# Four field copies per block in place of seven, and a new order for the last block of a recommendation tower

## The chip, the cores and the metric

One NeuronCore of a Trainium2 chip. The metric is the device time of one execution, in microseconds (us). TensorE (PE) multiplies matrices, VectorE (DVE) and ScalarE (ACT) work elementwise, GpSimd (POOL) issues the gathers, and SyncE (SP) issues the other DMAs. Each engine runs its own queue in order; semaphores tie the queues together.

## The reference

For 512 samples, 39 embedding rows of 16 numbers are gathered, and two layers of field interactions follow, then three dense layers:

```python
e = jnp.stack([tbl_0[ids[:, 0]], ..., tbl_38[ids[:, 38]]], axis=1)   # (512, 39, 16)
x0 = xk = e
for W in (W0, W1):                    # W0: 39*39 -> 128, W1: 39*128 -> 128
    Wr = W.reshape(39, xk.shape[1], 128)
    xk = jnp.einsum('bid,bjd,ijh->bhd', x0, xk, Wr)
    outs.append(xk)
z = jnp.sum(jnp.concatenate(outs, axis=1), axis=-1)       # (512, 256)
h = jnp.concatenate([z, dense_ctx], axis=1)               # (512, 272)
h = jnp.maximum(h @ W_top1 + b_top1, 0.0)                 # 512 wide
h = jnp.maximum(h @ W_top2 + b_top2, 0.0)                 # 256 wide
y = h @ W_top3
```

## The kernel before, in words

The batch is cut into 16 blocks (`BLOCKS`) of 32 samples; four blocks make a group, and there are 4 groups. A block has 512 columns (32 samples by 16 numbers). Block k goes through these steps:

- POOL gathers the block's rows with 9 indirect DMAs into one of three `gathered` buffers; in three blocks of four a tenth indirect DMA (`tenth`) fetches fields for four blocks at once, and SP moves its parts. `keep_pace` lets POOL wait for steps of earlier blocks.
- `split` on DVE cuts the numbers into three bf16 parts and transposes them into `turned`.
- First layer. All pairs of fields are formed as 6 tiles of 128 pairs. PE copies field rows to 128 partitions with a 0/1 matrix: one copy `first` and six copies `second`, in a ring of three PSUM banks `copies` (L718). ACT stores `first` (L583); DVE multiplies it with each `second` straight from PSUM (`product`, L506). ACT rounds each product to fp32r (`high`, L592), DVE takes the remainder (`low`, L514), and PE adds three matmuls per tile to `sums` (`tile`, L732 to L734). Squares of fields that no tile holds go through `squares` on ACT (L600, L602) and DVE (L520) and `sum_squares` on PE (L738).
- ACT stores `sums` as `x1` (`sums`, L608), PE transposes it (`x1`, L746), ACT and DVE split it into `turned_hi` (L616) and `turned_lo` (L545).
- Meanwhile `columns` (PE L700, ACT L573, DVE L528) lays the block's fields out, and SP spreads them into `diag` with 8 DMAs.
- Four `dot` steps (PE L757 to L759, three matmuls each) multiply `turned` by `diag`; ACT stores each (L626). `columns`, `x1` and `dot` share a ring of two PSUM banks `ring`; the PE step that takes a bank waits until the step two before it in `ring_order` is drained (`free_ring`).

After a group, `layer2` (39 matmuls, L768) contracts its dots with `W1` into the bank `tower`, and `tower` steps 0 to 3 run the dense layers: step 0 is ACT's copy `z2` (L631), step 1 the first dense layer (PE L781, L782), step 2 the second (L786). For groups 0 to 2 these are woven between the blocks that follow; the last group runs after its last dot, as its own code (L804 for the 39 matmuls). The dense context's share of the first dense layer is computed at the start for groups 0 to 2 (`h1_dense`) and added by DVE (`h1_sum`).

The order of every queue is written out by hand: `orders()` gives each step a place, 7 units per block, and sorts. In `TENSOR`, `SCALAR` and `VECTOR` stand the places of a block's steps, in `GROUP_TENSOR` and `GROUP_SCALAR` those of a group. Steps of blocks 13, 14 and 15 are interleaved at the end. A step is written below as name.block.number, as dot.13.1.

Of the kernel before, what the change touches and what calls it, by code (L numbers as in the profile page):

```python
# [23 lines left out]
GROUPS = BATCH // GROUP  # L24
COLS = BLOCK * DIM
# [7 lines left out]
LEFT = FIELDS * (FIELDS + 1) // 2 - TILES * P  # L33
# [6 lines left out]
def first_of_pair():  # L40

    return [p % FIELDS for p in range(P)]


def pair_tiles():

    first = first_of_pair()
    room = {i: TILES * first.count(i) for i in range(FIELDS)}  # L50
    partners = {i: [i] if i >= LEFT else [] for i in range(FIELDS)}
    need = {i: room[i] - len(partners[i]) for i in range(FIELDS)}
    open_fields = list(range(FIELDS))
    while open_fields:
        open_fields.sort(key=lambda i: (need[i], i))
        v = open_fields.pop(0)
        wins = need[v]
        for n, w in enumerate(open_fields):
            if n < wins:
                partners[v].append(w)  # L60
            else:
                partners[w].append(v)
                need[w] -= 1
        assert 0 <= wins <= len(open_fields)
    assert all(len(partners[i]) == room[i] for i in range(FIELDS))
    tiles = []
    for _ in range(TILES):
        tiles.append([partners[i].pop() for i in first])
    return tiles
# [7 lines left out]
def selections():  # L77


    sel = np.zeros((P, TILES + 1, P), np.float32)  # L80
    back = np.zeros((P, WIDE), np.float32)
    tiles = [first_of_pair(), *pair_tiles()]
    for n, fields in enumerate(tiles):
        for p, i in enumerate(fields):
            for part in range(3):
                sel[part_row(i, part), n, p] = 1
# [6 lines left out]
def pair_rows():  # L93


    first, none = first_of_pair(), FIELDS * FIELDS
    ij = np.full((TILES + 1, P), none)
    ji = np.full((TILES + 1, P), none)
    for t, second in enumerate(pair_tiles()):
        for p, (i, j) in enumerate(zip(first, second)):  # L100
            ij[t, p] = i * FIELDS + j
            if i != j:
                ji[t, p] = j * FIELDS + i


    for n in range(3):
        for i in range(LEFT):
            ij[TILES, FIELDS * n + i] = i * FIELDS + i
    return ij, ji
# [9 lines left out]
TENSOR = dict(first=-3.51, second=(-3.43, -3.32, -3.09, -2.19, -1.71, -0.56),  # L119
# [44 lines left out]
def build(nc, table, ids, w0_ij, w0_ji, w1, sel, back, ident, dense, wt1, bt1, wt2, bt2, wt3, out):  # L164
    ctx = ExitStack()
    with ctx:
# [503 lines left out]
        def _(pe):  # L670
# [33 lines left out]
            def copy_rows(what):  # L704
# [3 lines left out]
                if kind == "first":  # L708

                    pe.wait_ge(turned_ready, k + 1)  # L710
# [188 lines left out]
```

## Time and profile before

| | us |
|---|---|
| median of 3 runs | 248.63 (246.89 to 249.9) |
| the profiled execution | 249.48 |
| its span in the trace | 247.7 |
| mean granted TensorE clock of it | 0.97 of full |
| PE busy / DVE / ACT / POOL | 204.1 / 183.2 / 148.1 / 154.1 |

The trace starts at 0 and ends at 247.7; 1.8 us of the profiled execution lie around it. An engine's busy time is no measure of what bounds the kernel: POOL is finished at 204, the other engines work to the end.

### The profile page before, as it was taken

Reading aid. Unit: us, or ns where it says so; the run is one execution under the profiler, and the core shown is the slowest. Engines: PE = TensorE matmul, PEld = TensorE weight load, DVE = VectorE, ACT = ScalarE, POOL = GpSimd, SP = SyncE. Lnnn points to the kernel's source line nnn. Section 1 sums busy time; section 2 is a strip of 40 time slices with the busy share of each in tenths; the row PEclk is TensorE's granted clock in tenths of the full one; section 3 lists DMA queues with packets and bytes.
Section 4 is the critical chain, followed back from the end, with each engine's and each line's share of the span. In section 5 each row is a group of like instructions: output and inputs, shape, how many; then the busy total and the mean of one; then the engine's idle time right before and its main releaser. Section 6 shows DMA issues by size and latency. Waiting matters only on the chain.

```text
span 247.7 us, 3982 instructions
## 1 busy us (share of the span) xinstructions
PE 204.1 (82%) x1198; PEld 162.7 (66%) x1212; DVE 183.2 (74%) x340; ACT 148.1 (60%) x280; POOL 154.1 (62%) x161
## 2 busy tenths in 40 slices
PE   0277466594978498999998979999989799999796
PEld 0132334473755387888876768888757688888795
DVE  1487495886998796989798969888989697971201
ACT  2033445393968294959587839496968494965202
POOL 4877777777777777777777777777777770000000
PEclk9999979798899799999999999999999999999999
DMA  6402416162111111111111111110111110000000
GB/s 165 105 6 70 134 29 199 26 183 60 20 27 17 22 22 17 27 23 18 21 22 21 22 18 25 20 23 16 27 19 25 17 24 16 16 22 9 0 3 0
DMA packets 15592, 9.51 MB, mean 38 GB/s; under 512 B 7937, under 2 KB 14913, under 8 KB 15570
## 3 DMA queue, kind: packets, MB, share of 16 engines
q1 hardware_dynamic: 10578, 7.96, 11.8%
q0 software_dynamic: 4992, 1.29, 5.2%
q8 instruction: 10, 0.16, 0.3%
q14 instruction: 12, 0.10, 0.1%
HBM read 6.50 MB, written 0.00 MB: 26 GB/s over the span
## 4 chain that ended last, share of the span: by engine, by line
PE 45%; POOL 31%; issue 12%; DMA 5%; DVE 4%; ACT 1%; POOLq 0%
POOL gathered L414 29%; PE tower L768 8%; PE copies L718 6%; DMA gathered<-table,rows 5%; PE sums L734 4%; PE sums L732 4%; PE sums L733 4%; PE sums L804 4%; PE ring L757 3%; PE ring L759 2%; PE ring L758 2%; POOL tenth L414 2%; DVE turned L494 1%; PE ring L746 1%; PE tower L782 1%
## 5 line engine op out<-in xcount | busy, mean ns | idle before, releaser
L414 POOL DMA_INDIRECT gathered<-table,rows x144 | 142.3, 988 | 43.9 <-issue 39.9
L514 DVE TENSOR_TENSOR prod_lo<-prod,prod_hi 128x512 fp32r<-128x512 f32 x96 | 65.3, 694 | 2.8 <-ACT prod_hi L592 2.8
L506 DVE TENSOR_TENSOR prod<-first,copies 128x512 f32<-128x512 f32 x96 | 63.9, 680 | 2.7 <-ACT first L583 2.3
L592 ACT CAST prod_hi<-prod 128x512 fp32r<-128x512 f32 x96 | 58.2, 627 | 7.8 <-DVE prod L506 7.1
L718 PE MATMUL copies<-turned,sel_sb 128*128 128x512 bf16 x98 | 38.2, 434 | 25.7 <-DVE turned L494 25.4
L626 ACT COPY dots<-ring 128x320 f32<-128x320 f32 x62 | 42.7, 751 | 7.9 <-PE ring L759 6.8
L732 PE MATMUL sums<-prod_hi,w_hi 128*128 128x512 f32 x96 | 47.4, 494 | 0.1
L768 PE MATMUL tower<-dots,w_sb 128*128 128x128 f32 x234 | 38.9, 276 | 2.0 <-DVE turned L494 1.7
L768 PEld LDWEIGHTS tower<-dots,w_sb 128*128 128x128 f32 x234 | 36.9, 190 | 4.7 <-issue 0.8
L733 PE MATMUL sums<-prod_lo,w_hi 128*128 128x512 f32 x96 | 38.7, 403 | 0.0
L734 PE MATMUL sums<-prod_hi,w_lo 128*128 128x512 f32 x96 | 38.4, 400 | 0.0
L718 PEld LDWEIGHTS copies<-turned,sel_sb 128*128 128x128 bf16 x112 | 10.4, 102 | 40.2 <-DVE turned L494 30.6
L583 ACT COPY first<-copies 128x512 f32<-128x512 f32 x16 | 9.4, 586 | 45.6 <-remote 25.7
L757 PE MATMUL ring<-diag,turned_hi 128*128 128x320 f32 x64 | 26.6, 415 | 0.9 <-ACT dots L626 0.9
L476 DVE CAST parts<-gathered 128x160 bf16<-128x160 f32 x16 | 3.9, 244 | 23.9 <-DMA gathered<-table,rows 23.8
L734 PEld LDWEIGHTS sums<-prod_hi,w_lo 128*128 128x128 f32 x96 | 18.6, 194 | 4.4
L732 PEld LDWEIGHTS sums<-prod_hi,w_hi 128*128 128x128 f32 x96 | 19.2, 200 | 2.4 <-issue 1.1
L758 PE MATMUL ring<-diag,turned_hi 128*128 128x320 f32 x64 | 20.8, 324 | 0.0
L759 PE MATMUL ring<-diag,turned_lo 128*128 128x320 f32 x64 | 20.7, 324 | 0.0
L733 PEld LDWEIGHTS sums<-prod_lo,w_hi 128*128 128x128 f32 x96 | 19.0, 198 | 2.0
L757 PEld LDWEIGHTS ring<-diag,turned_hi 128*128 128x128 f32 x64 | 13.1, 205 | 4.8 <-issue 2.3
L545 DVE TENSOR_TENSOR turned_lo<-ring,turned_hi 128x512 fp32r<-128x512 f32 x16 | 10.8, 678 | 6.1 <-ACT turned_hi L616 6.0
(92 smaller groups left out, 256.3 us busy)
## 6 DMA issues: line engine op xcount, KB each, us to landing
diag<-columns SPq DMA_DIRECT2D x128, 20.0 KB
w_sb<-w SPq DMA_DIRECT2D x13, 192.0 KB
gathered<-table,rows POOLq DMA_INDIRECT x144
wt_sb<-wt SPq DMA_DIRECT2D x4, 256.0 KB, 3.2
sel_f<-sel SPq DMA_DIRECT2D x1, 448.0 KB, 3.2
w0a<-w_ij SPq DMA_DIRECT2D x1, 448.0 KB, 5.1
w0b<-w_ji SPq DMA_DIRECT2D x1, 448.0 KB, 6.1
tenth<-table,rows POOLq DMA_INDIRECT x12, 2.3
```

Of the source, the lines that this page charges most:

```text
L414: return pool.indirect_dma_start(to, None, table, bass.IndirectOffsetOnAxis(ap=rows[:, at:at + 1], axis=0))
L506: nc.vector.tensor_tensor(prod[:, m % NPROD, :], first[:, k % 2, :], copies[n % 3][:], ALU.mult)\
L514: nc.vector.tensor_tensor(prod_lo[:, m % NPART, :], prod[:, m % NPROD, :], prod_hi[:, m % NPART, :], ALU.subtract).then_inc(lo_ready, 1)
L592: nc.scalar.copy(prod_hi[:, m % NPART, :], prod[:, m % NPROD, :]).then_inc(hi_ready, 1)
L626: nc.scalar.copy(dots_at(k, s), dots_of(n)).then_inc(ring_drained, 1)
L718: pe.matmul(copies[n % 3][:], sel_sb[:, e, :], turned[:, k % NTURN, :], start=True, stop=True).then_inc(copied, 1)
L732: pe.matmul(to, w0_hi[:, t, :], hi, start=(t == 0), stop=False)
L733: pe.matmul(to, w0_hi[:, t, :], lo, start=False, stop=False)
L734: pe.matmul(to, w0_lo[:, t, :], hi, start=False, stop=(t == TILES - 1)).then_inc(tile_used, 1)
L757: pe.matmul(to, hi, columns_hi, start=True, stop=False)
L758: pe.matmul(to, hi, columns_lo, start=False, stop=False)
L768: mm = pe.matmul(tower[:, 0:GROUP], w1_sb[:, i, :], dots[:, g % 2, i, :], start=(i == 0), stop=(i == FIELDS - 1))
```

## The change: four copies, and a hand-written end

**Four copies.** Each partition now gets four fields instead of seven roles: PE makes four copies per block (`copy`), and the six products are the six pairs of them, `PAIRS` = (0,1), (0,2), (0,3), (1,2), (1,3), (2,3). `quads()` and `ordered_quads()` choose the fields so that each pair of fields occurs; pairs that occur twice get a zero weight. ACT stores copies 0, 2 and 1 (`lead`, `third`, `second`) instead of `first` alone. Products 0, 2, 4 and 5 read one input from PSUM; products 1 and 3 read both inputs from SBUF. The squares of all 39 fields now come from copy 0, and DVE's step for them is a scalar_tensor_tensor on 128 partitions with two SBUF inputs instead of a tensor_tensor on 64. One small DMA (`lows`) is added; `sel` is smaller (4 matrices instead of 7).

**The last block.** `columns` and tiles of block 15 stand earlier, its squares too; the four dots of block 14 leave the ordinary order. After the last tile a hand-written end follows: dot.14.0, x1 of block 15 in two halves over the two `ring` banks, then the other dots of 14 and those of 15, eight dots in four banks (three `copies` and `sums[0]`). Group 2's `layer2` runs at 4.0 matmuls per unit instead of 2.72, its tower steps stand earlier, and its dense context is four matmuls of its own in tower.2.1; those of group 3 follow the last dot.

```diff
-TENSOR = dict(first=-3.51, second=(-3.43, -3.32, -3.09, -2.19, -1.71, -0.56),
+TENSOR = dict(copy=(-3.51, -3.43, -3.32, -3.09),
-SCALAR = dict(first=-2.73, high=(-1.73, -1.71, -0.8, -0.66, 4.2, 4.84), squares=2.8, sums=6.9, columns=0.41,
+SCALAR = dict(lead=-2.73, third=-2.72, second=-0.9, high=(-1.73, -1.71, -0.8, -0.66, 4.2, 4.84), squares=2.8, sums=6.9, columns=0.41,
...
-                dict(layer2=6.49, rate=2.72, tower=(22.71, 30.79)))
-GROUP_SCALAR = ((23.33, 26.23, 29.15, 32.32), (22.1, 26.57, 28.3, 32.76), (21.63, 26.88, 34.6))
+                dict(layer2=6.49, rate=4.0, tower=(18.0, 23.6)))
+GROUP_SCALAR = ((23.33, 26.23, 29.15, 32.32), (22.1, 26.57, 28.3, 32.76), (16.4, 20.7, 26.0))
...
+LAST_TENSOR = dict(columns=-3.4, tile=(0.0, 1.0, 2.0, 3.0, 3.6, 4.0), sum_squares=3.8)
+LAST_SCALAR = dict(columns=-2.7, high=(-1.73, -1.71, -0.8, -0.66, 0.2, 0.6), squares=-0.6)
+LAST_VECTOR = dict(columns=-4.13, low=(-2.36, -1.86, -1.18, -0.66, -0.1, 0.1), squares=0.0)
+TURNED = dict(tensor=8.68, scalar=8.0, vector=7.5)
...
             def product(k, t):
-                n = copy_no["second", k, t]
-                dve.wait_ge(first_ready, k + 1)
-                dve.wait_ge(copied, n + 1)
+                left, right = PAIRS[t]
+                n = copy_no["copy", k, right]
+                dve.wait_ge(stored_ready[left], k + 1)
+                if t in FROM_BANK:
+                    dve.wait_ge(copied, n + 1)
+                    other = copies[n % 3][:]
+                else:
+                    dve.wait_ge(stored_ready[right], k + 1)
+                    other = stored_copy[:, right, k % 2, :]
...
-                half = square_parts[64:P, k % 2, :]
-                nc.vector.tensor_tensor(half, square[64:P, k % 2, :], half, ALU.subtract).then_inc(square_ready, 1)
+                of = square_parts[:, k % 2, :]
+                nc.vector.scalar_tensor_tensor(of, of, lows_sb[:, 1:2], square[:, k % 2, :], ALU.mult, ALU.add)\
+                    .then_inc(square_ready, 1)
...
+            pe.wait_ge(prod_ready, TILES * BLOCKS)
+            pe.wait_ge(sums_stored, LAST)
+            pe.wait_ge(ring_drained, len(ring_order))
+            pe.wait_ge(ring_low, len(low_no))
+            pe.wait_ge(diag_in[1 - BUFFER], 16 * SUB * ((LAST - 1) // 2 + 1))
+            end_dot(LAST - 1, 0)
+            end_turn(0)
+            end_turn(1)
+            for s in range(1, SUBS):
+                end_dot(LAST - 1, s)
+            pe.wait_ge(diag_in[BUFFER], 16 * SUB * (LAST // 2 + 1))
+            pe.wait_ge(end_low, 1)
+            pe.wait_ge(end_by_dve, 1)
+            end_dot(LAST, 0)
+            pe.wait_ge(end_by_dve, 2)
+            end_dot(LAST, 1)
+            pe.wait_ge(end_low, 2)
+            pe.wait_ge(end_by_act, 1)
+            end_dot(LAST, 2)
+            pe.wait_ge(end_by_dve, 3)
+            end_dot(LAST, 3)
...
+            end_dense(0)
+            end_dense(1)
+            pe.wait_ge(end_by_act, 2)
+            end_dense(2)
+            pe.wait_ge(end_by_dve, 4)
+            end_dense(3)
```

How the queues stand, at the places that matter. A row is line, operation, output<-inputs, size, and the count where it repeats. First ACT, from the storing of block 13's x1 to the first stored copy of block 15. Before:

```order
L608 COPY x1<-sums1 128x512
L573 CAST columns<-ring0 128x4x39
L600 ACTIVATE square<-first 128x512
L602 CAST square_parts<-square 128x512
L616 CAST turned_hi<-ring1 128x512
L592 CAST prod_hi<-prod 128x512
L583 COPY first<-copies0 128x512
```

And now:

```order
L679 COPY x1<-sums1 128x512
L640 CAST columns<-ring0 128x4x39
L702 COPY z2<-tower 128x128
L671 ACTIVATE square<-stored_copy 128x512
L673 CAST square_parts<-square 128x512
L687 CAST turned_hi<-ring1 128x512
L663 CAST prod_hi<-prod 128x512
L654 COPY stored_copy<-copies0 128x512
```

The copy z2 of group 2, which before stood one block later (ahead of squares.15), stands ahead of squares.14, x1.13, high.14.4 and the first stored copy of block 15.

PE, from the copies of block 15 to tile.14.4. Before:

```order
L718 MATMUL copies1<-turned,sel_sb 128x512
L718 MATMUL copies2<-turned,sel_sb 128x512
L757 MATMUL ring0<-diag,turned_hi 128x320
L758 MATMUL ring0<-diag,turned_hi 128x320
L759 MATMUL ring0<-diag,turned_lo 128x320
L768 MATMUL tower<-dots,w1_sb 128x128
L757 MATMUL ring1<-diag,turned_hi 128x320
L758 MATMUL ring1<-diag,turned_hi 128x320
L759 MATMUL ring1<-diag,turned_lo 128x320
L718 MATMUL copies0<-turned,sel_sb 128x512
L732 MATMUL sums0<-prod_hi,w0_hi 128x512
```

And now:

```order
L811 MATMUL copies1<-turned,sel_sb 128x512
L794 MATMUL ring0<-back_sb,turned 128x40 x4
L811 MATMUL copies2<-turned,sel_sb 128x512
L850 MATMUL ring1<-diag,turned_hi 128x320
L851 MATMUL ring1<-diag,turned_hi 128x320
L852 MATMUL ring1<-diag,turned_lo 128x320
L850 MATMUL ring0<-diag,turned_hi 128x320
L851 MATMUL ring0<-diag,turned_hi 128x320
L852 MATMUL ring0<-diag,turned_lo 128x320
L811 MATMUL copies0<-turned,sel_sb 128x512
L825 MATMUL sums0<-prod_hi,w0_hi 128x512
```

columns.15 stands ahead of the third copy and takes ring0, so that dot.13.1, the second of the dots, takes the bank of columns.15 and not that of an x1 step.

ACT, from the last stored copy of block 15 to the last two `high`. Now:

```order
L654 COPY stored_copy<-copies1 128x512
L663 CAST prod_hi<-prod 128x512 x2
L671 ACTIVATE square<-stored_copy 128x512
L673 CAST square_parts<-square 128x512
L708 ACTIVATE h1<-tower,bt1_sb 128x128 x4
L679 COPY x1<-sums0 128x512
L663 CAST prod_hi<-prod 128x512 x2
```

Before, x1<-sums0 of block 14 stood right behind the first of these pairs of prod_hi; now squares.15 and the four activations of tower.2.1 are ahead of it.

## Rows read from the trace of the kernel before

**Rows 1.** The page's chain that ended last: shares of the span by line

```profile
POOL gathered L414 29%; PE tower L768 8%; PE copies L718 6%; DMA gathered<-table,rows 5%; PE sums L734 4%; PE sums L732 4%; PE sums L733 4%; PE sums L804 4%; PE ring L757 3%; PE ring L759 2%; PE ring L758 2%; POOL tenth L414 2%; DVE turned L494 1%; PE ring L746 1%; PE tower L782 1%
```

**Rows 2.** The chain in order of time, from 195 us: start us, us, what

```profile
195.84 0.65 DVE turned L494
...
203.24 0.10 PE ring L700 x4
...
206.72 0.22 PE tower L768 x2
...
211.19 0.23 PE copies L718
...
217.66 0.44 PE ring L746 x4
...
221.28 0.15 PE ring L757
...
224.58 0.23 PE sums L734
224.81 0.86 PE copies L800 x6
225.67 0.22 PE sums L800 x2
...
226.48 1.79 PE tower L786 x16
...
230.77 0.70 DVE dots L555
...
231.61 8.95 PE sums L804 x78
```

**Rows 3.** Busy time by stretch: us, then busy (count) of PE, PEld, DVE, ACT, POOL, PE clock, DMA share, GB/s

```profile
196.80:224.80 28.00, 27.95 (x182) 24.37 (x182) 22.29 (x40) 21.38 (x39) 5.73 (x6) 1.00 0.10 20
```

**Rows 4.** Timeline of ACT, 203 to 223 us: start us, us, operation, [idle before it <- releaser]

```profile
203.91 0.64 ACT L600 ACTIVATE square<-first 128x512 f32<-128x512 f32 x1
...
206.75 0.59 ACT L616 CAST turned_hi<-ring 128x512 fp32r<-128x512 f32 x1 [1.55 <-PE ring L746]
...
209.47 0.58 ACT L583 COPY first<-copies 128x512 f32<-128x512 f32 x1 [1.62 <-remote]
...
215.54 0.58 ACT L608 COPY x<-sums 128x512 f32<-128x512 f32 x1
...
216.30 0.27 ACT L631 COPY z<-tower 128x128 f32<-128x128 f32 x1
...
218.62 1.14 ACT L592 CAST prod_hi<-prod 128x512 fp32r<-128x512 f32 x2
...
221.75 1.30 ACT L626 COPY dots<-ring 128x320 f32<-128x320 f32 x2 [2.00 <-PE ring L759]
```

**Rows 5.** Timeline of DVE, 206 to 212 us

```profile
206.45 0.24 DVE L476 CAST parts<-gathered 128x160 bf16<-128x160 f32 x1 [1.32 <-DMA gathered<-table,rows]
...
210.35 1.28 DVE L506 TENSOR_TENSOR prod<-first,copies 128x512 f32<-128x512 f32 x2
```

**Rows 6.** Timeline of DVE and of POOL, one stretched gather and the next

```profile
60.67 0.69 DVE L520 TENSOR_TENSOR square_parts<-square,square_parts 64x512 fp32r<-64x512 f32 x1
...
60.90 1.28 POOL L414 DMA_INDIRECT gathered<-table,rows  x1 [0.30 <-issue]
62.48 0.94 POOL L414 DMA_INDIRECT gathered<-table,rows  x1 [0.30 <-issue]
```

**Rows 7.** The page's groups: busy us, mean ns | idle before it, releaser

```profile
L414 POOL DMA_INDIRECT gathered<-table,rows x144 | 142.3, 988 | 43.9 <-issue 39.9
...
L476 DVE CAST parts<-gathered 128x160 bf16<-128x160 f32 x16 | 3.9, 244 | 23.9 <-DMA gathered<-table,rows 23.8
```

**Rows 8.** PE's wait for block 3's transposed parts, and the stretch behind it

```profile
59.81 0.38 PE L718 MATMUL copies<-turned,sel_sb 128*128 128x512 bf16 x1 [3.49 <-DVE turned L494]
...
60.00:63.00 3.00, 3.00 (x11) 2.51 (x10) 2.94 (x6) 2.62 (x5) 2.39 (x3) 0.52 0.21 41
```

More of the change, by code:

```diff
@@ L37, with quads, ordered_quads, place @@
 MOVE = 2
[L40 to L69, printed above, removed]
+def quads():
+    ring, rest = 36, 3
+    found = []
+    for g in range(ring):
+        found.append([g, (g + 1) % ring, (g + 5) % ring, ring + g % rest])
+        found.append([g, (g + 2) % ring, (g + 10) % ring, (g + 17) % ring])
+        found.append([g, (g + 3) % ring, (g + 14) % ring, (g + 23) % ring])
+    for r in range(6):
+        a, b, c = ([r + 6 * n, r + 6 * n + 18] for n in range(3))
+        found.extend([a + b, a + c, b + c])
+    found.append([ring, ring + 1, ring + 2, 0])
+    found.append([0, 1, 2, 3])
+    assert len(found) == P
+    return found
+def ordered_quads():
+    rows = quads()
+    owner = [None] * P
+    def place(field, seen):
+        for p, row in enumerate(rows):
+            if field in row and p not in seen:
+                seen.add(p)
+                if owner[p] is None or place(owner[p], seen):
+                    owner[p] = field
+                    return True
+        return False
+    for _ in range(SQUARES):
+        for field in range(FIELDS):
+            assert place(field, set())
+    ordered = []
+    for field, row in zip(owner, rows):
+        lead = row[0] if field is None else field
+        ordered.append([lead] + [i for i in row if i != lead])
+    roles = [owner[:p].count(field) if field is not None else SQUARES for p, field in enumerate(owner)]
+    return ordered, roles
 def part_row(field, part):
@@ L150, in orders @@
                 else:
[L151 to L152 removed]
+                    items.extend((STEPS * k + step, (name, k, n)) for n, step in enumerate(steps))
     for g in range(GROUPS - 1):
@@ L295, in build @@
         last_y = sem("last_y")
-        copy_order = [x for x in pe_order if x[0] in ("first", "second")]
+        copy_order = [x for x in pe_order if x[0] == "copy"]
         copy_no = {what: n for n, what in enumerate(copy_order)}
@@ L810, in _ @@
             for what in pe_order:
-                if what[0] in ("first", "second"):
+                if what[0] == "copy":
                     copy_rows(what)
-                elif what[0] == "last_dense":
-                    last_dense()
                 else:
```

225 lines of the change are left out of this document (149 added, 76 removed).

## The prediction

> **What bounds the kernel now.** I read the chain that ended last first. It names POOL for 29% of the span and PE lines for most of the rest [rows 1]: up to about 195 us the gathers set the pace, and the chain then goes through DVE's transpose of block 14 [rows 2] into PE and never leaves it until block 15's last tile ends at 224.81. The busy time by stretch confirms it: PE is busy 27.95 of the 28.00 us from 196.8 to 224.8, DVE 22.3, ACT 21.4 [rows 3]. The reader is to see that block 15's gathered rows arrive at 206.45 [rows 5], while PE still works off a backlog. From 224.81 a chain of handovers (dense matmuls, x1, two halves of turned, four dots in two banks) leads to the 39 matmuls of the last second layer at 231.61, 6.80 us later [rows 2]; what follows them, up to 247.7, the change leaves nearly as it is. So three things count: when gathers deliver, when tile.15.5 ends, and the stretch from there to the 39 matmuls.
>
> **Prices on PE**, as the chain has them [rows 2]: 0.22 per second-layer or dense matmul (a pair of records), 0.23 per copy or 512-column matmul, so 0.70 per tile, 0.44 per dot (three of 0.15), 0.44 per x1, 1.79 for tower step 2, 0.10 for columns, 1.08 for four dense-context matmuls of 16 rows (0.86 and 0.22; their handover included). On ACT and DVE instructions of 512 columns follow each other faster than they last: two prod_hi take 1.14, one ends 0.62 after its start, so one step is 0.52; two dots of 0.75 take 1.30, step 0.55 [rows 4]; two products take 1.28, step 0.60 [rows 5].
>
> **If PE's own work alone counted.** Up to tile.15.5 the change takes from PE six copies (1.38), four dots of block 14 (1.76) and five second-layer matmuls that the higher rate moves ahead of copy.14.0, into the wait for turned.14 (1.10). It adds tower.2.2, which stood after x1.15 (1.79), and four dense matmuls in tower.2.1 (0.88). Net -1.57: the last tile would end at 223.24. This holds only where PE waits for nobody, and three waits are added.
>
> **Wait 1, ACT for the second layer.** Now z2 stands ahead of squares.14, x1.13, high.14.4 and the first stored copy of block 15. From copy.14.0's end at 196.76 to the last second-layer matmul of group 2 PE has: 3 copies 0.69, 23 second-layer matmuls 5.06, four dots 1.76, four tiles 2.80, sum_squares 0.23, columns 0.10, x1.13 0.44. Sum 11.08, so 207.84. (The same sum for the order before, with 6 copies' worth 1.38 and 15 such matmuls, gives 206.77 where the chain has 206.94 [rows 2]: good to 0.2.) In the profile ACT did squares.14 at 203.91 and x1.13 at 206.75 [rows 4], so ACT now idles from about 204.8 to 207.9. Then, in steps a little under the durations except where one step reads the other: z2 0.16, square 0.68, its rounding 0.53, turned_hi 0.49, high 0.52: x1.13 at 209.3 (before 206.75), the first stored copy at 210.3 (before 209.47), the third copy 210.8, columns.15 211.3, high.14.5 211.4. DVE waits for turned_hi: turned_lo.13 at 209.9, low.14.4 210.5, squares.14 211.2, product.15.0 211.9 (before 210.35 [rows 5]), columns.15 212.5, done at 212.85.
>
> **Wait 2, PE for columns.15.** PE reaches the copies of block 15 at 209.2 and dot.13.0 at 210.6 (turned_lo.13). dot.13.1 needs the bank of columns.15, which DVE frees at 212.85. Queued behind it on PE are the fourth copy, tile.14.4, the whole tower.2.1 (12 matmuls, 2.64) and the other dots: dot.13.1 ends at 213.3, tile.14.4 at 214.2, tower.2.1 at 216.9, dot.13.2 at 217.3, dot.13.3 at 217.75, then sum_squares and tiles 14.5, 15.0, 15.1 (2.33): 220.1.
>
> **Wait 3, PE for x1.14.** ACT can store dot.13.2 at 217.35, dot.13.3 at 217.9, the second copy at 218.45, high.15.2 at 218.95; high.15.3 waits for product.15.3, which waits for that second copy (219.05 on DVE), so 219.75. Then squares.15 (1.21), four activations of tower.2.1 (4 by 0.27, as the 128-column z2 [rows 4]), and only then sums.14: start 222.5, done 223.1 (before it started at 215.54 [rows 4]). PE, at x1.14 since 220.1, stands 3.0 us. From 223.1: x1.14 0.44, tile.15.2 0.70, tower.2.2 1.79, three tiles 2.10, sum_squares 0.23: the last tile ends at 228.4, 3.6 later than before. low.15.5 would be there at 225.7, so DVE is not last.
>
> **The new end.** From the last tile: dot.14.0 covers the first x1 half's copy (about 0.37, between 0.27 for 128 columns and 0.58 for 512 [rows 4]); two transposes per half (0.44 in all), three dots of 14, four of 15, a few hundredths of waits: 8 by 0.44 + 0.44 + 0.1 = 4.1. turned_hi and turned_lo by halves run under the dots of 14: the last half is ready about 1.8 after the last tile, its first user comes at 2.3. DVE's dots of 0.70 [rows 2] at a step of 0.65 and ACT's keep up, since four banks are in turn. The dense matmuls stand after the dots, not before: 1.08. Sum 5.1, against 6.80. So the 39 matmuls start at 233.5 instead of 231.6: **+1.9** for the tail.
>
> **The gathers.** Steady blocks stay with POOL: the gather instructions wait for nothing but 0.30 of issue [rows 6, 7], DVE idles 23.8 us over 15 blocks for gathers [rows 7], 1.6 a block. What the copies add there has this cover: two stored copies on ACT (2 by 0.49; ACT has 6.6 of 28 us free [rows 3]), product 3's wait for the second copy, which stands behind two dots on ACT (about 0.8 on DVE); PE gets lighter by 0.7. But the gather stream itself can be stretched. A gather takes 0.94, and where DVE is in an instruction with two SBUF inputs as it starts, more: the squares step 60.67 to 61.36 and the gather from 60.90 took 1.28 [rows 6]. That is DVE's end less about 0.12. Products from PSUM show no such effect. Per block there are 7 such instructions (six prod_lo, one square); the mean gather is 988 ns, which is 142.3 - 144 by 0.94 = 6.9 us of stretch [rows 7], 0.062 per such instruction. Products 1 and 3 become two-SBUF: 2 by 15 blocks before the last gather by 0.062 = **+1.8**. Bounds: 0, if their places, which follow the landing of the gathers, never meet a start; 3.9, if they fall at random (chance 0.55 by a mean rest of 0.24 each). I take 1.8, measured on their neighbours. It shifts everything behind it one for one, as block 14's arrival starts PE's backlog.
>
> The Trainium skill ("SBUF — State Buffer", "Who interferes with whom") says that a DVE instruction with two SBUF inputs contends with a GpSimd instruction that reads SBUF. By this rule, the trace agrees: the 1.28 us gather. The rule by itself has an exclusive lock and no frequency, so it leaves the sum at anything between the two bounds.
>
> The squares step as scalar_tensor_tensor is not in the trace. Its neighbour with two SBUF inputs of 512 elements lasted 0.69 [rows 6], and I take that, so nothing. Nor is there a reason for less. The smaller `sel` and the extra DMA lie at the start, under the first gathers.
>
> **The sum.** 1.9 + 1.8 = 3.7. The profiled execution would go from 249.48 to 253.2; it lay 0.85 above the median, and from the median of 248.63 I forecast **252.3 us**.
>
> **Rivals.**
>
> *PE's work decides (not slower).* If ACT and DVE have more room than my walk gives, through an earlier z2 and dot.13.1 not held, the last tile ends at 223.24 and the 39 matmuls start at 228.3: -3.3, or 245.3, with no stretch of gathers. For it: PE has 27.95 of 28.00 busy [rows 3]. Against it: ACT, in order, cannot do squares.14 before the second layer is over, and this alone costs product.15.0 1.5 us. It decides once waits 2 and 3 together are below 1.6 us. Chance 0.13.
>
> *Half of it.* The three waits cost about the 1.7 us that the new end gives back plus the 1.57 of lighter work, the gathers stretch by up to 2: 248 to 251. Chance 0.27.
>
> *The clock falls.* Behind a wait of PE of 3.49 the granted clock was 0.52 for 3 us, the lower level of 1.2 GHz [rows 8]; behind 1.69 (the wait for turned.14) it stayed at 1.00, 2.4 GHz [rows 3]. Wait 3 is 3.0 us, between the two. If it falls for 3 us, half of the work that fits in them at 1.00 is left over: +1.5, so 253.8. Chance 0.15.
>
> *The squares step takes twice as long.* With 1.38 instead of 0.69 it delays product.15.0 by 0.7 and takes nearly all that is left of DVE's 1.6 per block (0.8 for product 3, 0.7 here): 252.3 + 0.7 = 253.0, and up to 1 more where single blocks have less room. Chance 0.10. The Trainium skill ("Vector Engine (DVE) Microarchitecture Reference", "Points that are easy to get wrong") says that this form with two non-bf16 SBUF sources halves throughput; no run here shows it yet.
>
> *As forecast,* 251.2 to 253.5: chance 0.35.
>
> **How the numbers follow.** A measurement of this kernel tells about 1% (2.5 us) from no change; the three runs spread by 3.0. Faster needs under 246.1: the first rival, 0.13. Within 1%, up to 251.1: the second rival, 0.27, and the edge of the forecast, 0.05: 0.32. Slower: the rest, 0.55. For the range I leave out half of the first rival and the far end of the clock with full stretch: 246.6 to 255.3.
>
> **What would show it.** Wait 1: in the trace of after, ACT's z2 of group 2 at about 208 to 210 with over 2 us of idle ahead, waiting for PE. Wait 2: dot.13.1 on PE waiting for DVE's columns step. Wait 3: x1.14 on PE behind 2 to 4 us of idle, released by ACT's copy to x1. New end: 5.1 from the last tile to the first of the 39 matmuls. Gathers: a mean over 988 ns, about 1000, and the last gather starting 1.8 later than 203.3. Squares: 0.69 each. I am wrong if PE shows no idle of over 1 us between 209 and 225, or if DVE's idle for gathers has vanished, in which case the steady blocks have a new bound.

## The result: 12.8 us slower, where 3.7 was forecast

The changed kernel took 262.1 us in the median of 10 runs (259.5 to 266.3), the kernel before 249.3 (246.9 to 251.5): ratio 1.048 [1.043, 1.053]. (A ratio leaves out runs that are over 1.5% above the fastest of their kernel, three of these ten, one or none of most others and two of e10's four; a median does not, so the medians alone would give 1.051.) The direction was forecast, the size was not. The profiled execution was the fastest of all: 257.61 us, its span 255.8, so 4.4 above the 253.2 of the forecast's own sum; the other half of the miss lies between this run and the median. Each execution lists its mean granted TensorE clock. Of all twelve of after the five slowest (262.4 to 266.3 us) have 0.923 to 0.941 and the profiled one 0.967, so a lower clock goes with the slowest. The two runs at the median itself (261.8 and 262.35 us) have 0.954, which profiles below have with a fallen clock in the end (e1) and without one (e9, 0.953).

The chain of after in order of time shows the last blocks (start us, us, what):

```profile
214.90 0.39 PE ring L850
...
216.52 0.41 PE tower L875 x2
216.94 0.42 PE tower L876 x2
217.35 0.22 PE tower L877 x2
...
221.22 0.48 ACT dots L697
...
222.32 0.65 ACT stored_copy L654
...
223.00 0.70 DVE prod L561
...
224.25 0.63 ACT square L671
...
225.43 0.72 ACT h L708 x3
...
226.56 0.48 ACT x L679
...
227.09 0.76 PE ring L839 x4
...
229.13 2.70 PE tower L881 x16
...
234.16 0.15 PE copies L909
```

In before the chain never left PE from 196 to 224.81 [rows 2]. Now it goes from 221.2 to 227.1 through ACT and DVE: two dots, the second copy, product.15.3 that waits for it, a high, squares.15, four activations, and only then x1<-sums, just as the walk for Wait 3 had it. The three waits stand in the timeline of PE; the bracket gives the idle time ahead of the row and what ended it:

```profile
212.81 0.38 PE L850 MATMUL ring<-diag,turned_hi 128*128 128x320 f32 x1 [0.68 <-DVE turned_lo L601]
214.90 0.39 PE L850 MATMUL ring<-diag,turned_hi 128*128 128x320 f32 x1 [1.42 <-DVE columns L584]
...
227.09 0.76 PE L839 MATMUL ring<-ident_f,x 128*128 128x128 f32 x4 [3.20 <-ACT x L679]
```

Their sources stand in the timelines of ACT and DVE. On ACT z2 waits for the second layer, and the dots wait for PE, which is in tower.2.1. DVE waits for turned_hi, and product.15.0 starts at 213.84, where before had it at 210.35 [rows 5]; product.15.3 waits for the second copy.

```profile
210.01 0.27 ACT L702 COPY z<-tower 128x128 f32<-128x128 f32 x1 [3.31 <-PE tower L861]
...
221.22 1.32 ACT L697 COPY dots<-ring 128x320 f32<-128x320 f32 x2 [3.90 <-PE ring L852]
```

```profile
211.98 0.69 DVE L601 TENSOR_TENSOR turned_lo<-ring,turned_hi 128x512 fp32r<-128x512 f32 x1 [2.27 <-ACT turned_hi L687]
...
213.18 0.75 DVE L575 SCALAR_TENSOR_TENSOR square_parts<-square_parts,lows_sb,square 128x512 fp32r<-128x512 f32 x1
213.84 0.68 DVE L561 TENSOR_TENSOR prod<-stored_copy,copies 128x512 f32<-128x512 f32 x1
...
223.00 0.69 DVE L561 TENSOR_TENSOR prod<-stored_copy 128x512 f32<-128x512 f32 x1 [4.87 <-ACT stored_copy L654]
```

Behind the third wait the clock fell to its lower level (0.50, 1.2 GHz). Where [rows 3] had 1.00 throughout, the stretches of after have (us, busy of PE, PEld, DVE, ACT, POOL, clock, DMA share, GB/s):

```profile
224.00:226.00 2.00, 0.00 (x0) 0.00 (x0) 2.00 (x4) 1.97 (x6) 0.00 (x0) 1.00 0.12 31
226.00:228.00 2.00, 0.91 (x5) 0.89 (x6) 0.50 (x2) 2.00 (x7) 0.00 (x0) 0.88 0.12 31
228.00:230.00 2.00, 2.00 (x9) 1.73 (x8) 2.00 (x4) 0.56 (x2) 0.00 (x0) 0.50 0.01 4
230.00:232.00 2.00, 2.00 (x14) 1.95 (x14) 0.14 (x1) 0.13 (x1) 0.00 (x0) 0.77 0.00 0
```

The page's groups that answer to [rows 7]: the gathers have 2.0 us more, and a group is new, the products from SBUF waiting for a stored copy. Of its 13.3 us of idle time 4.87 are one wait in block 15, so the other blocks have 0.56 each, where 0.8 was forecast. DVE's idle for gathers fell only from 23.8 to 23.1.

```profile
L463 POOL DMA_INDIRECT gathered<-table,rows x144 | 144.3, 1002 | 43.9 <-issue 41.4
...
L561 DVE TENSOR_TENSOR prod<-stored_copy 128x512 f32<-128x512 f32 x32 | 22.0, 687 | 13.3 <-ACT stored_copy L654 13.3
...
L525 DVE CAST parts<-gathered 128x160 bf16<-128x160 f32 x16 | 4.1, 254 | 23.1 <-DMA gathered<-table,rows 23.1
```

### The profile page after: what moved, and what is told of

Same layout as the page of the kernel before. It is cut to its first block and busy times, and to the rows that moved or that the text cites. A ratio compares the mean times of both kernels' runs of the same rounds, so it can differ in the third digit from the quotient of the medians.

```text
span 255.8 us, 3964 instructions
## 1 busy us (share of the span) xinstructions
PE 200.4 (78%) x1159; PEld 160.4 (63%) x1172; DVE 183.7 (72%) x343; ACT 159.5 (62%) x314; POOL 156.1 (61%) x161
## 5 line engine op out<-in xcount | busy, mean ns | idle before, releaser
L463 POOL DMA_INDIRECT gathered<-table,rows x144 | 144.3, 1002 | 43.9 <-issue 41.4
L654 ACT COPY stored_copy<-copies 128x512 f32<-128x512 f32 x48 | 27.8, 605 | 45.8 <-remote 29.7
L561 DVE TENSOR_TENSOR prod<-stored_copy,copies 128x512 f32<-128x512 f32 x64 | 43.4, 678 | 1.3 <-ACT stored_copy L654 1.3
L811 PE MATMUL copies<-turned,sel_sb 128*128 128x512 bf16 x51 | 18.6, 438 | 29.6 <-DVE turned L543 29.3
L697 ACT COPY dots<-ring 128x320 f32<-128x320 f32 x56 | 37.5, 768 | 6.1 <-PE ring L852 6.0
L861 PE MATMUL tower<-dots,w_sb 128*128 128x128 f32 x234 | 36.5, 277 | 1.0 <-DVE turned L543 0.5
L861 PEld LDWEIGHTS tower<-dots,w_sb 128*128 128x128 f32 x234 | 34.0, 190 | 3.9 <-issue 0.9
L561 DVE TENSOR_TENSOR prod<-stored_copy 128x512 f32<-128x512 f32 x32 | 22.0, 687 | 13.3 <-ACT stored_copy L654 13.3
L811 PEld LDWEIGHTS copies<-turned,sel_sb 128*128 128x128 bf16 x64 | 5.3, 102 | 38.3 <-DVE turned L543 33.0
L850 PE MATMUL ring<-diag,turned_hi 128*128 128x320 f32 x56 | 22.3, 398 | 3.4 <-DVE columns L584 1.4
L525 DVE CAST parts<-gathered 128x160 bf16<-128x160 f32 x16 | 4.1, 254 | 23.1 <-DMA gathered<-table,rows 23.1
L851 PE MATMUL ring<-diag,turned_hi 128*128 128x320 f32 x56 | 18.4, 329 | 0.0
L852 PE MATMUL ring<-diag,turned_lo 128*128 128x320 f32 x56 | 18.3, 327 | 0.0
```

The source lines that it names most:

```text
L463: return pool.indirect_dma_start(to, None, table, bass.IndirectOffsetOnAxis(ap=rows[:, at:at + 1], axis=0))
L561: nc.vector.tensor_tensor(prod[:, m % NPROD, :], stored_copy[:, left, k % 2, :], other, ALU.mult)\
L654: nc.scalar.copy(stored_copy[:, c, k % 2, :], copies[n % 3][:]).then_inc(stored_ready[c], 1)
L697: nc.scalar.copy(dots_at(k, s), dots_of(n)).then_inc(ring_drained, 1)
L811: pe.matmul(copies[n % 3][:], sel_sb[:, c, :], turned[:, k % NTURN, :], start=True, stop=True).then_inc(copied, 1)
L850: pe.matmul(to, hi, columns_hi, start=True, stop=False)
```

## The experiments

Two numbers of each profile divide the time: the **arrival**, when DVE's split of block 15 starts ([rows 5] for before), and the **tail** from there to the first of the 39 matmuls. PE's backlog starts with block 14, so the last column has the stretch from the split of block 14 to the same matmul; where the two differ, as in e1 and e8, the last is the better measure. Ratios are to the kernel before in the same series of runs; e1 to e4 ran together, as did e5 to e8, e9 to e12 and e13 to e16. Arrival and tail are of one execution each: the same kernel before has 206.45 in one and 205.34 in another.

| kernel | copies | ratio, 95% | arrival | tail | from block 14 |
|---|---|---|---|---|---|
| before | 7 | 1 | 206.45 | 25.16 | 37.33 |
| after | 4 | 1.0479 [1.0431, 1.0526] | 207.68 | 32.02 | 43.57 |
| e1 z2 later | 4 | 1.0357 [1.0285, 1.043] | 211.45 | 30.74 | 43.53 |
| e2 columns later | 4 | 1.029 [1.0213, 1.0367] | 210.93 | 29.34 | 41.87 |
| e3 x1 first | 4 | 1.0373 [1.0288, 1.0458] | 211.43 | 29.83 | 42.41 |
| e4 all three | 4 | 1.0146 [1.01, 1.0193] | 211.49 | 25.68 | 38.18 |
| e5 copies alone | 4 | 1.0155 [1.0068, 1.0242] | 209.29 | 24.18 | 36.41 |
| e6 products from the bank | 4 | 1.0429 [1.0334, 1.0524] | 208.14 | 34.81 | 46.53 |
| e7 third wait filled | 4 | 1.0389 [1.03, 1.0478] | 209.07 | 34.47 | 46.45 |
| e8 context summed by DVE | 4 | 1.0406 [1.0314, 1.0497] | 208.67 | 31.47 | 43.99 |
| e9 all waits filled | 4 | 1.0367 [1.0315, 1.042] | 209.03 | 30.40 | 41.93 |
| e10 end alone | 7 | 1.0152 [1.0076, 1.0229] | 204.61 | 30.25 | 42.03 |
| e11 end alone, no waits | 7 | 1.0044 [0.9991, 1.0096] | 204.89 | 27.12 | 38.90 |
| e12 copies alone, bank | 4 | 1.009 [1.0032, 1.0149] | 208.14 | 24.21 | 36.43 |
| e13 best end | 7 | 0.9964 [0.9927, 1.0001] | 205.55 | 23.99 | 36.08 |
| e16 before again | 7 | one run, 247.93 us | 205.34 | 24.66 | 37.27 |
| e17 best with four | 4 | 1.0046 [1.001, 1.0082] | 208.01 | 24.05 | 35.88 |

**e1 to e4: the three waits.** The places of steps on the last block, one wait each, then all.

```diff
 e1
-GROUP_SCALAR = (..., (16.4, 20.7, 26.0))
+GROUP_SCALAR = (..., (18.9, 20.7, 26.0))
 e2
-LAST_TENSOR = dict(columns=-3.4, ...   LAST_SCALAR = dict(columns=-2.7, ...   LAST_VECTOR = dict(columns=-4.13, ...
+LAST_TENSOR = dict(columns=-1.9, ...   LAST_SCALAR = dict(columns=-0.93, ...  LAST_VECTOR = dict(columns=-1.8, ...
 e3
-LAST_SCALAR = dict(... squares=-0.6)   GROUP_SCALAR = (..., (16.4, 20.7, 26.0))
+LAST_SCALAR = dict(... squares=-0.05)  GROUP_SCALAR = (..., (16.4, 20.97, 26.0))
```

> The changed kernel, but ACT's copy z2 of group 2 stands behind high.14.5 instead of ahead of squares.14. Theory A (three waits in series make the tail): ACT no longer idles 3.3 us for the second layer, x1.13 is stored at about 208.5 to 209 instead of 211.4, product.15.0 starts 1.5 us sooner than 213.84, and PE's waits at dot.13.0 (0.68) and dot.13.1 (1.42) shrink by 1.5 together; the span falls by about 1.5 us, ratio to the kernel before about 1.04. Rival B (PE is held at x1.14 whatever comes before): PE's idle there grows by as much, and the span stays within 0.5 us.

> The changed kernel, but the columns step of block 15 stands behind dot.13.3 on PE, behind the store of dot.13.3 on ACT and behind low.15.1 on DVE. Theory A: dot.13.1 no longer waits for DVE's columns step, PE's 1.42 us of idle ahead of it go, everything behind it on PE and ACT comes 1.4 us sooner, ratio about 1.042. Rival B: no change, since the wait at x1.14 takes it up, or the late columns make the spread into diag late and the dots of block 15 wait for it (then slower than 1.048).

> The changed kernel, but ACT stores block 14's sums right behind high.15.3, ahead of squares.15 and the four activations of tower.2.1. Theory A: sums.14 at about 224.3 instead of 226.44, PE's wait at x1.14 falls from 3.2 to about 1 us, TensorE's clock doesn't fall behind it (1.00 in 226 to 232 instead of 0.50 to 0.88), tower.2.2 takes 1.8 instead of 2.7 us but waits about 1 us for the activations; the last tile ends 2.5 to 3 us sooner, ratio about 1.035. Rival B (the clock decides): more than 4 us, because most runs have more than one such fall.

> The changed kernel with all three moves: z2 behind high.14.5, columns of block 15 behind dot.13.3, sums.14 behind high.15.3. Theory A (the three waits are most of the loss): the last tile ends 5 to 6 us sooner than 234.0, near 228.5, the clock stays at 1.00 through the tail, and the ratio is 1.015 to 1.025; what is left is the stretched gathers (2 us) and the long tower.2.1. Rival B (the copies are what costs): ratio still over 1.035.

By the ratios each wait alone gives 1 to 2% back (the intervals of e1 and e2 lie below that of after, that of e3 meets it), and all together 3.3%: the waits carry most of the loss. In its one profile e1 gains nothing from block 14 on (43.53 against 43.57): x1.14 waits 3.20 as in after, and the clock is at 0.50 from 228 to 234. e3 missed its expectation too. x1.14 waits only 0.98 and tower.2.2 another 0.87, but the clock fell behind these two:

```profile
228.00:230.00 2.00, 1.13 (x7) 0.65 (x6) 0.80 (x2) 1.97 (x7) 0.00 (x0) 0.93 0.12 31
230.00:232.00 2.00, 2.00 (x10) 2.00 (x11) 1.70 (x3) 1.28 (x3) 0.00 (x0) 0.50 0.06 14
```

With e4 PE waits only 0.45, 0.36 and 0.87, and its clock stays at 1.00; tower.2.2, 2.70 in the chain of after, is back near the 1.79 of [rows 2]:

```profile
225.07 0.66 PE L839 MATMUL ring<-ident_f,x 128*128 128x128 f32 x4 [0.36 <-ACT x L679]
...
227.30 2.05 PE L881 MATMUL tower<-h,wt_sb 128*128 128x128 f32 x16 [0.87 <-ACT h L708]
229.10 0.48 PE L825 MATMUL sums<-prod_hi,w_hi 128*128 128x512 f32 x1
```

(From 227.30 to 229.10 are 1.80 for tower.2.2; 2.05 is until its modelled end.) What is left is 1.5%; its stretch from block 14 is 0.85 longer than that of before, the rest is in the arrival.

**e5, e12: the copies alone.** Four copies, products and squares of after on the order and the end of before. In e12 products 1 and 3 read their second input from PSUM:

```diff
-                    other = stored_copy[:, right, k % 2, :]
+                    other = copies[n % 3][:]
...
+                    elif of == 2:
+                        pe.wait_ge(prod_ready, TILES * was + 4)
+                        pe.wait_ge(stored_ready[of], was + 1)
```

> The kernel before with the four copies alone (stored copies on ACT, products 1 and 3 from SBUF, the squares step as scalar_tensor_tensor); the order of the last block, group 2 and the end stay as before. Theory A (the reordered end is what costs, and the copies cost the stretched gathers): gathers' mean about 1002 ns as in the changed kernel, last gather 1.5 to 2.5 us later than 203.3, PE's backlog 1.4 us lighter, so the span between -0.5 and +2 us and the ratio 1.00 to 1.01. Rival B (the copies carry most of the loss, by product 3's wait and DVE's lost slack): ratio over 1.02.

> The four copies alone on the kernel before, its end untouched, but products 1 and 3 read their second input from the PSUM bank and not from SBUF (the bank of the third copy is held until product 3 is over). Theory A (the copies cost 1.0155 because DVE instructions with two SBUF inputs stretch the gathers): gathers back to about 990 to 1000 ns and a ratio of 1.003 to 1.01. Theory B (they cost through the two more stored copies on ACT and product 3's wait for one of them): the ratio stays at 1.012 to 1.018 whatever the gathers do, since product 3 here still waits for copy 1.

Copies alone cost 1.0155, from the bank 1.009; the intervals overlap. In both the stretch from block 14 is 0.9 shorter than in before (36.4 against 37.3), and the arrival is later: by 3.95 and 2.8 against e16, by 2.8 and 1.7 against before. So the copies cost by the arrival alone.

**e6, e8: two suspects of after.** e6 is e12's edit on after. e8 gives group 2's dense context back to DVE, as before had it:

```diff
-SUMMED = GROUPS - 2
+SUMMED = GROUPS - 1
-GROUP_VECTOR = (23.59, 23.68)
+GROUP_VECTOR = (23.59, 23.68, 20.87)
```

> The changed kernel, but products 1 and 3 read their second input from the PSUM bank (after ACT's copy of it is done, and the bank is held until product 3), so they are no longer instructions with two SBUF inputs. Theory A (such instructions hold up gathers): the sum of the gathers' busy time falls from 144.3 to about 142.3 us, the last gather starts about 2 us sooner than 205.0, ratio about 1.04. Rival B (the stretch depends only on where the squares and prod_lo steps fall): gather time unchanged within 0.5 us and the ratio within 0.003 of 1.048.

> The changed kernel, but group 2's dense context is added by DVE from h1_dense as before, so tower.2.1 has 8 matmuls on PE instead of 12, and ACT's part is one activation of 512 columns instead of four of 128. Theory A (the mixed matmuls of 16 and 128 rows are dear: 4.05 us for 12, where 8 take 1.76): dot.13.2 comes 2.2 us sooner, sums.14 about 2 us sooner, ratio 1.035 to 1.042. Rival B: DVE's addition (0.69 us) and the handover PE to DVE to ACT eat it, ratio unchanged within 0.003.

Neither can be told from after. For e6 the gathers' busy time stayed too (144.2 us, where 142.3 was expected). For e8 the chain shows a saving:

```profile
217.67 0.43 PE tower L876 x2
218.09 0.26 PE tower L877 x2
218.36 0.22 PE tower L876 x2
```

Eight matmuls of tower.2.1 run from 217.67 to 219.70, twelve in after from 216.52 to 220.74, so 2.2 less. Three things take it back, counted from block 14's split. The clock was at 0.50 behind the two small waits, so tower.2.1 starts 1.1 later than in after. Then ACT waits for DVE's new step, and x1.14, which waited 3.20, waits 4.01:

```profile
225.74 0.63 ACT L705 ACTIVATE h<-h 128x512 f32<-128x512 f32 x1 [1.26 <-DVE h L592]
```

That takes 0.9 more, and x1.14 starts only 0.2 sooner. Behind it the clock is low for longer than in after, which costs 0.65 up to the last tile. A step ahead of a wait that another queue sets can give its saving to the wait, and here the clock took more of it than the wait did.

**e7, e9: the clock.** Matmuls with a weight of zeros keep PE busy where it would wait; e7 has twelve ahead of x1.14, e9 also three and six ahead of the first two dots of 13.

```diff
+            def keep_awake(b, times):
+                for _ in range(times):
+                    pe.matmul(sums[b][:], zero_w[:], w0_hi[:, 0:4, :]..., start=False, stop=False)
...
             def turn_x1(k):
+                if k == BLOCKS - 2:
+                    keep_awake(BUFFER, 12)
                 pe.wait_ge(sums_stored, k + 1)
...
             def dot(k, s):
+                if k == BLOCKS - 3 and s < 2:
+                    keep_awake(1 - BUFFER, (3, 6)[s])
```

> The changed kernel with 12 more matmuls of 512 columns and zero weights, added to the open sums of block 15 in PE's wait for x1.14 (2.8 us of work, 3.2 us of wait). Theory A (the fall of the clock behind that wait costs time): clock 1.00 in 226 to 232 us, tower.2.2 in 1.8 us instead of 2.7 and x1.14 and tile.15.2 at full speed, the last tile 1.3 to 1.6 us sooner, ratio about 1.042. Rival B: the clock doesn't matter there (ratio unchanged), or the added work delays x1.14 (slower).

> The kernel after, with PE kept busy through all three waits: matmuls of 512 columns with a weight of zeros, three ahead of dot.13.0, six ahead of dot.13.1, twelve ahead of x1.14, that add zeros to a bank of sums. Nothing of the result changes, and the three releases come when they came. Theory A (the clock has a part of its own: the profiled run of the kernel with only the third wait filled still fell to 0.50 from 216 to 226, behind the two small waits): no slice below 0.95 between 200 us and the end, and a ratio to before of 1.02 to 1.03 instead of the 1.048 of after. Theory B (only the idle time counts, the clock is a detail): 1.040 to 1.048.

In e7's profile, the slowest of its four runs, the two small waits (0.68 and 1.41) are the same as in after, and here the clock fell behind them. First e7, then e9, where nothing of this was left:

```profile
206.00:214.00 8.00, 7.35 (x54) 5.83 (x53) 5.76 (x13) 4.41 (x10) 1.14 (x2) 1.00 0.08 16
214.00:222.00 8.00, 6.57 (x23) 4.62 (x23) 5.12 (x9) 3.64 (x8) 0.00 (x0) 0.69 0.04 11
222.00:230.00 8.00, 8.00 (x31) 6.84 (x32) 1.51 (x3) 3.18 (x6) 0.00 (x0) 0.67 0.03 8
230.00:238.00 8.00, 7.76 (x45) 6.50 (x44) 4.14 (x7) 4.66 (x12) 0.00 (x0) 1.00 0.06 14
```

```profile
206.00:214.00 8.00, 8.00 (x57) 6.45 (x55) 5.61 (x13) 4.41 (x10) 1.23 (x2) 1.00 0.07 16
214.00:222.00 8.00, 7.98 (x42) 5.88 (x42) 5.23 (x10) 3.81 (x8) 0.00 (x0) 1.00 0.04 11
222.00:230.00 8.00, 7.52 (x40) 6.18 (x40) 4.13 (x7) 7.08 (x15) 0.00 (x0) 1.00 0.08 21
230.00:238.00 8.00, 7.98 (x52) 6.96 (x51) 4.63 (x9) 3.42 (x8) 0.00 (x0) 1.00 0.00 1
```

e6 fell in the same place (0.61 from 214 to 222, 0.53 from 222 to 230), and its tail is 2.8 longer than after's, though x1.14 waited 1.65 instead of 3.20. With the waits filled and no release brought forward, e9's four runs lie within 257.4 to 258.2, where after's timed runs spread from 259.5 to 266.3, and the ratio falls from 1.048 to 1.037 with intervals that don't meet (the two were timed in different series, each against its own runs of before). I put that 1.1%, 2.8 us, down to the clock, apart from the idle time itself. By the medians alone it would be 1.3%. e9's expectation of 1.02 to 1.03 was too much.

**e10, e11, e13: the end alone.** Seven copies, first of all with the whole new end as after has it (e10), then with the three places of e4 (e11), then also with e8's edit and tower.2.2 behind tile.15.3 (e13):

```diff
 e10, on after
-TENSOR = dict(copy=(-3.51, -3.43, -3.32, -3.09),
+TENSOR = dict(first=-3.51, second=(-3.43, -3.32, -3.09, -2.19, -1.71, -0.56),
...
 e13, on e11
-                dict(layer2=6.49, rate=4.0, tower=(18.0, 23.6)))
+                dict(layer2=6.49, rate=4.0, tower=(18.0, 24.05)))
```

> The seven copies, products and squares of before, with the whole new end and its order as after has them. Theory A (copies and end add up: the copies alone gave 1.0155): the end alone gives about 1.03, with the same three waits in the trace, and gathers of about 990 ns. Theory B (the end hurts only because the stored copies stand in ACT's queue and make product 3 wait): under 1.015. PE has three copies per block more, 0.7 us, so the last tile would be a little later than that sum.

> As the kernel with the end alone, but with the three places moved that took the waits away with four copies (z2 of group 2 behind high.14.4, columns of block 15 behind the dots of 13, x1 of 14 stored ahead of squares and of the tower's activations). Theory A (the new end without its waits is neutral or a small gain, and what is left of 1.0146 with four copies is the copies' own price of 1.0155): 0.995 to 1.005. If PE's lighter tail is worth what was forecast (1.7 us at the end), 0.993, which would be a version ahead of before. Theory B (the new end costs by itself, by the four dense matmuls and a late tower step): 1.01 to 1.02.

> Seven copies as before, the new end without its three waits, and two more places: group 2's dense context comes from the start again and is added by DVE (no 16-row matmuls in tower.2.1, which with the other eight took 4.05 us where eight alone took 1.99), and tower.2.2 stands behind tile.15.3, where its activations are over (its wait was 0.84). Theory A (PE sets this stretch once it waits for nobody): up to 2.9 us less than the kernel with the end alone and no waits (1.0044), so 0.993 to 0.998. Theory B (what PE gains there goes into a wait for low.15.4 and low.15.5, since DVE and the arrival of block 15 come next): 1.000 to 1.005.

e10's four times go with their mean clock: 252.2 and 252.8 us at 0.98 and 0.96, 256.6 and 257.0 at 0.94. The first two are 3.8 us over the mean of before (the ratio of 1.0152); the other two are 4.3 slower still, which I put down to a fall of the clock, not shown by a trace (only the run of 252.8 has a profile, and its end is at 1.00). The waits (0.69 and 1.59 ahead of the dots, 1.67 ahead of x1.14) are two thirds of the end's price: without them it is 1.0044 (the intervals overlap a little). With the dense matmuls gone too and tower.2.2 later it is 0.9964, just short of a gain that can be told from none. e13's profile has no wait over 0.51 us from the copies of block 15 on:

```profile
214.98 0.25 PE L760 MATMUL ring<-back_sb,turned 128*128 128x40 bf16 x4 [0.24 <-ACT dots L664]
...
220.35 2.05 PE L848 MATMUL tower<-h,wt_sb 128*128 128x128 f32 x16 [0.51 <-ACT h L672]
```

**e14 to e16: what the copies cost by.** These kernels issue one gather per block less, from block 3 on, e14 on before and e15 on e5; that part of the computation is left out (the wait for the rows is lowered to match). e16 is the kernel before once more.

```diff
                 for q in range(OWN):
                     keep_pace(k, q + 1)
-                    gather(gathered[:, k % NGATHER, q, :], OWN * k + q).then_inc(block_in[k % NGATHER], 16)
+                    if k < NGATHER or q < OWN - 1:
+                        gather(gathered[:, k % NGATHER, q, :], OWN * k + q).then_inc(block_in[k % NGATHER], 16)
```

> The kernel before without the ninth gather of each block from block 3 on, so that part of the computation is left out (those fields keep the values of an earlier block). POOL has 1.24 us less to do per block. Measure for e15: if gathers set the pace of the steady blocks, block 15's rows arrive up to 16 us earlier, less what PE, DVE and the tiles that POOL waits for then take. Expected 236 to 245 us.

> The four copies alone on the kernel before, and likewise without the ninth gather of each block from block 3 on. Theory A (the copies cost 1.0155 only through stretched gathers, which now have room): equal to e14 within 0.5%. Theory B (they cost through ACT's two more stored copies per block and product 3's wait for one of them, which delay the blocks themselves): slower than e14 by 1.5% or more, since nothing hides that now. Theory C (PE sets the pace once the gathers don't, and four copies take 0.7 us per block from PE): faster than e14 by 1 to 3%.

> The kernel before, unchanged, for the profile beside the others of this chip. Theory A (the mean of a gather depends on the kernel and its places, not on the chip): 980 to 990 ns, and prod_lo of DVE ends ten or so stretched gathers. Theory B (chips differ): 1000 ns or more.

Both take 237.8 us, ratios 0.9591 and 0.9601: once POOL has more room, four copies cost nothing in sum, though ACT stores two more per block. The profiles divide this sum: block 15 arrives 1.3 later in e15 (195.17 against 193.89), its 131 gathers being 1.1 us longer in all, and the tail is 1.7 shorter (24.90 against 26.56). So in these two PE's lighter work counts in the tail and not in the steady blocks, and the 1.5% that four copies cost with all gathers fits the gathers. The pages of e5, e11, e16 and e4, one row each (busy us, mean ns):

```profile
L436 POOL DMA_INDIRECT gathered<-table,rows x144 | 145.5, 1011 | 43.9 <-issue 41.1
```

```profile
L441 POOL DMA_INDIRECT gathered<-table,rows x144 | 141.0, 979 | 43.9 <-issue 41.8
```

```profile
L414 POOL DMA_INDIRECT gathered<-table,rows x144 | 140.5, 976 | 43.9 <-issue 39.3
```

```profile
L463 POOL DMA_INDIRECT gathered<-table,rows x144 | 148.2, 1029 | 43.9 <-issue 42.1
```

Five profiles with seven copies and all gathers have 976 to 988, twelve with four have 1000 to 1029. Not all of this is the kernel: e1 to e4 differ from after only in the last blocks, and have 1025 to 1029 where after has 1002. Within one series, e9 to e12, it is 979 and 981 with seven copies, 1003 and 1012 with four. Which instructions do it can be counted in the timelines: a stretched gather (over 0.99 us) ends about 0.82 after the DVE instruction that it met, as in e4, POOL and then DVE:

```profile
83.35 1.47 POOL L463 DMA_INDIRECT gathered<-table,rows  x1 [0.30 <-issue]
```

```profile
83.33 0.67 DVE L569 TENSOR_TENSOR prod_lo<-prod,prod_hi 128x512 fp32r<-128x512 f32 x1
```

Sums of what goes beyond 0.94, by that instruction (count of gathers, `tenth` among them):

| kernel | prod_lo | products 1, 3 | squares |
|---|---|---|---|
| before | 3.0 (10) | none | 1.8 (11) |
| e16 before again | 2.7 (12) | none | 0.8 (7) |
| after | 6.1 (16) | 1.0 (3) | 0.2 (1) |
| e5 copies alone | 7.2 (18) | 1.7 (7) | none |
| e12 from the bank | 7.1 (18) | none | 0.3 (1) |
| e4 | 9.7 (23) | 1.4 (5) | 0.3 (1) |

The two new two-SBUF products take 1.0 to 1.7, near the 1.8 of the forecast, and the squares give about 1 back. The rest is the old prod_lo: it meets the start of a gather 16 to 23 times where it was 10 to 12, for 0.4 us each where it was 0.2 to 0.3. That the DVE steps around it moved is the likely reason; no run tests it.

**e17: all that helped, with four copies.** The edits of e4, e6, e8 and e13 together, on after.

> The kernel after with all that helped: the three waits gone, group 2's dense context from the start, tower.2.2 behind tile.15.3, products 1 and 3 from the bank. Theory A (four copies cost by stretched gathers, of which the bank gives back a quarter; the end is worth what it was with seven copies, 0.9964): 1.003 to 1.01, and the last tile behind block 15's split by as long as with seven copies or 0.7 less. Theory B (in this end PE's 0.7 us per block count at last): 0.995 to 1.002.

1.0046: its tail (24.05) equals e13's with seven copies (23.99), and its arrival is 2.5 later. So four copies gain nothing in the best order that was tried; from block 14 on the two are 35.88 and 36.08.

## Why the prediction was wrong, step by step

Measured from block 14's split (194.28 before, 196.13 after), forecast and profiled run of after:

| | forecast | after |
|---|---|---|
| z2 of group 2 on ACT | 13.6 | 13.9 |
| product.15.0 on DVE | 17.6 | 17.7 |
| dot.13.1 on PE | 18.6 | 18.8 |
| end of tower.2.1 | 22.6 | 24.6 |
| x1.14 on PE | 28.8 | 31.0 |
| end of the last tile | 34.1 | 38.0 |
| first of the 39 matmuls | 39.2 | 43.6 |

- **Gathers, +1.8: right by luck in the profiled run** (+1.85 in the arrival of block 14), too small elsewhere. The number is the difference of two single executions, and e16, the same kernel as before, has block 14 another 1.55 sooner; copies alone cost 1.0155, 3.9 us (e5). The step that failed here is "measured on their neighbours": it counted the new instructions only, and held the old ones' meetings with gathers fixed. It also took all 6.9 us of stretch for the prod_lo and the squares, which have 4.8 of it; by its own rule that gives 1.3. That the upper bound of 3.9 is nearer is luck too, since it was for products 1 and 3, and these have 1.0 to 1.7.
- **Waits 1 and 2: right**, with their sources, to 0.3 us.
- **The first step that failed: "the whole tower.2.1 (12 matmuls, 2.64)".** It took 4.22 in the chain (four times 0.41, 0.42, 0.22). The four 16-row matmuls in a row had 0.27 each [rows 2]; in turn with 128-row ones they take 0.41, and the 128-row one behind them 0.42 instead of 0.22. That is +1.6 at x1.14, since ACT's walk to x1<-sums starts from the dots behind tower.2.1, and e8's tower.2.1 took 2.03 without them. The other 0.5 by which x1.14 was late is spread over the steps ahead and behind, none over 0.25.
- **Wait 3: right in kind, place and size** (3.20 for 3.0).
- **"The clock falls", a rival at 0.15 and +1.5, is what happened**, in two places. Behind x1.14, the stretch to the last tile's end took 7.07 instead of 5.26: +1.8 in the profiled run. Behind waits 1 and 2, which the prediction did not name as a risk, it fell in the profiles of e6, e7 and, for about 3 us, e8; e10's slower runs are 4.3 us apart from the others. After's timed runs have no profile; that the same fall puts its median 4.5 us above the profiled run is inferred from the lower mean clock of the five slowest and from e9, and stays open for the runs with 0.954. **The second step that failed** is this rival's way of judging each wait by itself against two rows, 3.49 and 1.69: in e3 the clock fell behind waits of 0.98 and 0.87. With +1.5 at a chance of 0.15 the clock hardly counted in the forecast; as far as is known it is the largest term of the miss.
- **The new end, 5.1: took 5.5**, against 6.8. The transposes had 0.71 where 0.44 was set.
- **The squares step**: 0.75, against 0.69 in [rows 6] for half the partitions. The rival of twice as long is out. The rule of the Trainium skill ("Vector Engine (DVE) Microarchitecture Reference", "Points that are easy to get wrong") that this form with two non-bf16 SBUF sources halves throughput does not show in this case, where 0.69 would have become 1.38.
- **"PE's work decides"** and **"half of it"**: out. PE's 0.7 us less per block shows only from block 14 on, where it is worth 0.9 (e5, e12).

Added up in ratios: copies 1.6%, the end with the clock up 1.5% (e10), the clock 1.1% (e9); 0.6% is left to copies and end together, as x1.14's wait is 3.20 with four copies and 1.67 with seven. Each of these has an interval of 0.5 to 0.9% to either side, so the division is rough. Why the clock falls in some executions and not in others of the same kernel stays open, and so does why DVE's steps land on gather starts more often with four copies.

## What to carry to other kernels

A reordered tail has to be walked on every queue, with each handover priced: three steps moved ahead of their inputs cost more than the lighter work and the shorter end gave back. The clock can fall behind several short waits of PE close together, in some executions and not in others, so such a risk belongs in the forecast of the median. Where one stream sets the pace, ask of each edit how it moves the old instructions against that stream, not only what the new ones cost.

## What the runs showed that was not expected

- Waits of 0.7 and 1.4 to 1.6 us, about 2 us apart, were followed by a clock of 0.50 for some 13 us (e6), 10 us (e7) and 3 us (e8), and by 1.00 in three other profiles (after, e3, e10).
- Twenty-one more matmuls, all with weights of zero, made the kernel faster (1.048 to 1.037, timed in two series) by filling PE's waits.
- Four 16-row matmuls in turn with eight of 128 rows cost 2.2 us (after against e8); four in a row took 1.08 with their handover [rows 2].
- With the same gathers, which DVE instruction meets the start of one went with a mean of 979 to 1012 ns within one series, and the same steady blocks had 1002 in one series and 1029 in another.
